# Decoder layers on one Trainium2 core: a new order of TensorE's work in two cross attentions, and a normalisation moved from GpSimd to VectorE

## The chip, the cores and the metric

The kernel runs on one core of a Trainium2 chip. The metric is the device time of one execution in microseconds (us); lower is better. The core's engines are TensorE (PE in the profile, its weight loads PEld), VectorE (DVE), ScalarE (ACT), GpSimd (POOL) and SyncE (SP), which issues the DMAs.

## The reference

Two decoder layers work on x of 16 batches x 56 tokens x 512 features. Each layer is a self-attention, a cross attention to a context of 1500 tokens per batch, and a feed-forward part, each followed by a residual sum and a layer norm. There are 32 heads of 16 features; in the cross attentions 4 query heads share one of 8 key heads. The second layer's self-attention is causal and its cross attention has one mask of 56 x 1500 for all batches. What the change touches is this:

```python
# cross attention, both layers; the mask in the second one only
scores = jnp.einsum('bghnd,bgsd->bghns', query, key) / D_HEAD ** 0.5
scores = jnp.where(mask, scores, jnp.finfo(scores.dtype).min)
attention = jax.nn.softmax(scores, axis=-1)
out = jnp.einsum('bghns,bgsd->bghnd', attention, value)
# second self-attention
attn = jax.nn.softmax(scores, axis=-1)
out = jnp.einsum('bkgts,bksd->bkgtd', attn, Vh)
```

## The kernel before

`decoder_kernel` runs five phases one after the other, with a barrier between them: context projection woven with the first self-attention; the first cross attention (`cross_attention(..., 0)`, without mask); the first layer's feed-forward part woven with the second self-attention; the second cross attention (`cross_attention(..., 1)`, `masked`); the last feed-forward part. Waits on semaphores are written by hand, and every engine runs its own list of instructions in order.

**Cross attention.** There are 16 windows, one for each batch, of two halves `h` (4 key heads each). A half goes over the context in `NCH` = 12 steps `k` of 128 tokens (the last one has 92). TensorE's order within a step is written out in `window` (L1470 to L1494) and has three kinds of work:

- `scores` (L1455 to L1468): four products that give two units of 128 tokens x 448 columns in banks `sps`, a ring of `SR` = 3. ScalarE takes the exponential of each unit into `p` (L1529). The scores of step k+1 need a bank that ScalarE frees with the first unit of step k.
- a maxima job (L1395 to L1422), for the next window's softmax: products of queries and 500 keys into one of `MR` = 2 double banks `mps`. VectorE reduces each with one `tensor_reduce` (L1570). There are `NJ` = 11 jobs in a half; jobs 0 to 3, 6 and 7 are of the kind "pair" (128 columns of weights), 8 to 10 "mid" (64), job 4 "one" and job 5 "two" (32). Job n waits until job n-2 is reduced (`m_red`, L1480). In the step of job 4 (`JS`) three transposes follow (L1430, L1434); VectorE then runs `after_transposes` (L1577) and counts the job as reduced at its end. After job 0 VectorE also takes the negated maximum of the half before (L1575).
- sums (`pv_step`, L1438 to L1453): the products of exponentials and values of one chunk of 128 tokens, in `ops`. Chunk 0 of a half waits until ScalarE has copied out the sums of the half before (`output_copy`, L1514), which ScalarE does after the fourth exponential of the half, and after the last chunk of the half before.

In every step TensorE runs the scores, then one job (none in step 11), and in odd steps the sums of two chunks, k-3 and k-2:

```python
if k % 2 == 1:
    for back in (3, 2):
        if k >= back:
            pv_step(o, i, u, h, k - back)
```

Without a mask the operands of scores and jobs have 50 and 48 rows, and two products run side by side in two halves of the rows; with the mask they have 106 and 104 rows, and products follow each other. The last window has no jobs, since there is no next window. Ahead of window 0 the 22 jobs of the first window run alone.

**Second self-attention.** In each of its 8 rounds (one tile of 128 tokens) four blocks `r` of 128 x 512 scores go through: VectorE adds the mask, takes the maximum and subtracts it (`mask_and_maximum`, L656), ScalarE takes the exponential (L746), VectorE sums and inverts the sums (`sums`, L666), GpSimd multiplies the block by the inverse (L779, semaphore `n_sb`), and TensorE transposes the block (L553). The steps of the parts are woven by the numbers they `yield`, so each engine's order is fixed: on VectorE `sums(0)` stands ahead of the copy of the transposed x1 (L693), on which the query products wait (L585), and `sums(2)` stands behind the squares of the feed-forward part and `mask_and_maximum(3)`, and ahead of the low half of the queries (L706) and `sums(3)`. On TensorE the transposes of block 2 stand ahead of the down projection (L969) and those of block 3 behind it. In the last round there is no feed-forward part.

Of the kernel before, what the change touches and what calls it, by code (L numbers as in the profile page):

```python
# [10 lines left out]
ALU = mybir.AluOpType  # L11
# [6 lines left out]
CH, NCH = 128, 12  # L18
NP, PT = 500, 3
H, G, J, HD = 32, 8, 4, 16  # L20
SP_ = 64
# [314 lines left out]
class SelfAttention:  # L336
# [271 lines left out]
    def vector_front(self, dve, i):  # L608
        nc, s, L0, bank, chain, at = self.nc, self.s, self.layer == 0, self.bank, self.chain_front, self.front_at
        chain.begin(i)  # L610
        yield at
        if isinstance(i, int) and i == 0:
            if L0:
                dve.wait_ge(self.setup, 1)
            else:
                self.loaded(dve, i, "mask")
                self.prepare_mask(dve)
                dve.wait_ge(s["keep_sb"], 1)
        if not L0:
            yield at + 2  # L620
            dve.wait_ge(s["xT_ps"], i + 1)
            nc.vector.tensor_copy(self.xT[:, :, :], bank[0][:, :].rearrange("p (c t) -> p c t", c=KC)).then_inc(s["xT_sb"], 1)  # L622
        yield at + 5
        self.loaded(dve, i, *(("bq", "bv") if L0 else ("rope",)), "causal")
        dve.wait_ge(s["qk_ps"], i + 1)
        qT = self.qT[:, :, :].rearrange("p a b -> p (a b)")
        if L0:
            for t in range(4):
                last = nc.vector.tensor_scalar(self.qT[:, t, :], bank[1][:, t * 128:(t + 1) * 128],
                                               self.bq[:, t:t + 1], 0.25, ALU.add, ALU.mult)  # L630
            last.then_inc(s["q_sb"], 1)
            dve.wait_ge(s["v_ps"], i + 1)

            def pairs(ap, hh):
                return ap.rearrange("p (m s d) -> p m s d", s=2, d=HD)[:, :, hh, :]
            for hh in range(2):
                last = nc.vector.tensor_tensor(self.vz[:, :, hh, hh * HD:(hh + 1) * HD], pairs(self.v_bank, hh),
                                               pairs(self.bv[:, :], hh), ALU.add)
            last.then_inc(s["v_sb"], 1)
        else:  # L640
            def tab(r, reps):
                return self.rope[:, r, :].unsqueeze(1).to_broadcast([128, reps, SP_])

            def by(ap):
                return ap.rearrange("p (r q) -> p r q", q=SP_)
            rot, k = self.rot, self.kT[:, 0, :]
            chain.link(nc.vector.tensor_tensor(by(rot[:, :]), by(bank[2][:, :]), tab(1, 8), ALU.mult))
            chain.link(nc.vector.tensor_tensor(by(qT), by(bank[1][:, :]), tab(0, 8), ALU.mult))
            nc.vector.tensor_tensor(qT, qT, rot[:, :], ALU.add).then_inc(s["q_sb"], 1)
            dve.wait_ge(s["q_sb"], i + 1)  # L650
            dve.wait_ge(s["v_ps"], i + 1)
            chain.link(nc.vector.tensor_tensor(by(rot[:, 0:128]), by(bank[0][:, 128:256]), tab(3, 2), ALU.mult))
            chain.link(nc.vector.tensor_tensor(by(k), by(bank[0][:, 0:128]), tab(2, 2), ALU.mult))
            nc.vector.tensor_tensor(k, k, rot[:, 0:128], ALU.add).then_inc(s["k_sb"], 1)

        def mask_and_maximum(r):  # L656
            sc = self.sc[:, r, :, :]
            dve.wait_ge(s["s_ps"], 4 * i + r + 1)
            nc.vector.tensor_tensor(sc, self.s_bank[r][:, :].rearrange("p (h k) -> p h k", h=8),
                                    self.causal[:, :].unsqueeze(1).to_broadcast([128, 8, SP_]), ALU.add).then_inc(s["s_add"], 1)  # L660
            dve.wait_ge(s["s_add"], 4 * i + r + 1)
            chain.link(nc.vector.tensor_reduce(self.mx[:, r, :], sc, AX.X, ALU.max))
            nc.vector.tensor_tensor(sc, sc, self.mx[:, r, :].unsqueeze(2).to_broadcast([128, 8, SP_]),
                                    ALU.subtract).then_inc(s["s_sub"], 1)

        def sums(r):  # L666
            dve.wait_ge(s["p_sb"], 4 * i + r + 1)
            chain.link(nc.vector.tensor_reduce(self.sm[:, r, :], self.sc[:, r, :, :], AX.X, ALU.add))
            nc.vector.reciprocal(self.rs[:, r, :], self.sm[:, r, :]).then_inc(s["rs_sb"], 1)

        for r in range(5):
            yield at + 8 + r * self.pace
            if r < 4:
                mask_and_maximum(r)
            if r >= 1:
                sums(r - 1)
        assert chain.k == chain.per_round, (chain.k, chain.per_round)
# [85 lines left out]
    def gpsimd_front(self, pool, i):  # L763
        nc, s, at = self.nc, self.s, self.front_at
        yield at + 6
        self.loaded(pool, i, "parity")
        pool.wait_ge(s["k_sb"], i + 1)
        for hh in range(2):
            last = nc.gpsimd.tensor_scalar(self.kz[:, hh, :, :], self.kT[:, :, :], self.parity[:, hh:hh + 1], None, ALU.mult)
        last.then_inc(s["kz_sb"], 1)  # L770
        if self.layer == 0:
            self.loaded(pool, i, "bo")
            pool.wait_ge(self.x_ready, 16 * i + 16)
            ge(pool, s["y_sb"], i)
            nc.gpsimd.tensor_tensor(self.xr[:, :], self.x[:, :], self.bo[:, :], ALU.add).then_inc(s["xr_sb"], 1)
        for r in range(4):
            yield at + 10.5 + r * self.pace
            pool.wait_ge(s["rs_sb"], 4 * i + r + 1)
            nc.gpsimd.tensor_tensor(self.sc[:, r, :, :], self.sc[:, r, :, :],  # L779
                                    self.rs[:, r, :].unsqueeze(2).to_broadcast([128, 8, SP_]), ALU.mult).then_inc(s["n_sb"], 1)  # L780
# [441 lines left out]
def cross_attention(nc, io, scr, layer):  # L1222
# [8 lines left out]
    NJ, JS = 11, 4  # L1231
    KD = 3 * HD
    with ExitStack() as ctx:
        a = Arena(nc, ctx, f"xa{layer}")
        masked = layer == 1
# [7 lines left out]
        PR, SR, MR = 12, 3, 2  # L1243
# [145 lines left out]
        def _(pe):  # L1389
# [48 lines left out]
            def pv_step(o, i, u, h, k):  # L1438


                if k == 0:
                    if h == 0:
                        pe.wait_ge(v_in[u], 16 * (i + 1))
                    if o > 0:
                        pe.wait_ge(o_sb, o)
                pe.wait_ge(p_sb, 2 * NCH * o + 2 * k + 2)
                n = rows_of(k)
                for c in range(4):
                    r, s = (c // 2, c % 2) if masked else (c % 2, c // 2)
                    unit = 2 * NCH * h + 2 * k + r  # L1450
                    mm = pe.matmul(ops[32 * c:32 * c + 32, 0:QG], v[u][0:n, (k * G + 4 * h + c) * VS:(k * G + 4 * h + c) * VS + 32],  # L1451
                                   p[0:n, unit % PR, s * QG:(s + 1) * QG], start=(k == 0), stop=(k == NCH - 1))
                mm.then_inc(pv, 1)  # L1453
# [16 lines left out]
            def window(w, i, u, first, last):  # L1470
                for h in range(2):
                    o = 2 * w + h
                    it, ut = (i, 1) if u == 0 else (i + 1, 0)
                    for k in range(NCH):
                        scores(w, i, u, h, k)
                        n = 2 * NJ * (w + 1) + (h if last else NJ * h + k)
                        bank = (h if last else NJ * h + k) % MR
                        special = k == JS
                        if (special if last else k < NJ):
                            pe.wait_ge(m_red, n - MR + 1)  # L1480
                            mm = None if last else maximum_job(k, bank, it, ut, h, 2 * w + 2 + h)
                            if special:
                                other = transposes(bank, 1 - h, None if last and h == 1 else o + 1,
                                                   1 - h, None if first and h == 0 else o - 1)
                                mm = mm if other is None else other
                            mm.then_inc(m_ps, 1)
                        if k % 2 == 1:
                            for back in (3, 2):
                                if k >= back:
                                    pv_step(o, i, u, h, k - back)  # L1490
                                elif h == 1:
                                    pv_step(o - 1, i, u, 0, k - back + NCH)
                                elif not first:
                                    pv_step(o - 1, i - (1 - u), 1 - u, 1, k - back + NCH)  # L1494

            for h in range(2):
                for j in range(NJ):
# [245 lines left out]
```

## Time and profile before

| | us |
|---|---|
| median of 3 runs | 2539.88 |
| lowest, highest run | 2538.57, 2540.16 |
| profiled execution | 2538.25 |
| its span, first to last instruction | 2536.5 |
| TensorE busy in the span | 2162.8 (85%) |
| VectorE busy | 1446.3 (57%) |
| ScalarE busy | 1140.6 (45%) |
| GpSimd busy | 130.5 (5%) |

The profile is of one execution; its times are in us from the first instruction. A row of the timeline gives start, length, engine, line, operation, output and inputs, shapes, the number of like instructions merged, and in brackets how long the engine sat idle before it and what ended that. An engine that sits idle but is not awaited by another costs nothing.

### The profile page before, as it was taken

How to read it: one execution, taken by the hardware profiler on the slowest of the kernel's cores; microseconds unless marked ns; L12 is line 12 of the kernel's file. 1: busy time of each engine (PE TensorE's matmuls, PEld its weight loads, DVE VectorE, ACT ScalarE, POOL GpSimd, SP SyncE). 2: the span in 40 equal slices, each digit the busy share in tenths (PEclk: the TensorE clock that was granted, in tenths of full speed). 3: DMA queues.
4: the chain of work that ended last, by engine and by line, in shares of the span. 5: the costliest groups of instructions: out<-in, count | busy, mean ns of one | idle time of the engine just before them, and what ended most of it. 6: DMA issues, size and time to landing. Idle time of an engine off the chain costs nothing. (4 is left out here: it accounts for less than half of the span.)

```text
span 2536.5 us, 53800 instructions
## 1 busy us (share of the span) xinstructions
PE 2162.8 (85%) x22810; PEld 1300.5 (51%) x22810; DVE 1446.3 (57%) x2164; ACT 1140.6 (45%) x2351; POOL 130.5 (5%) x174
## 2 busy tenths in 40 slices
PE   6999999999964888888858888888449999999966
PEld 4666676766741333333336666666314545455433
DVE  4344354344425888888524444444347777777636
ACT  3343343343322888888811111111107777777721
POOL 0011001001000000000000000000000000000000
PEclk9999999999985999999978999998659999999987
DMA  7545465464433333433160010000253333333120
GB/s 266 191 161 177 147 206 157 143 220 135 146 112 76 79 75 82 91 75 84 31 213 9 18 26 19 18 11 11 38 104 59 65 73 73 74 70 68 39 87 29
DMA packets 149735, 238.29 MB, mean 94 GB/s; under 512 B 77480, under 2 KB 91544, under 8 KB 149496
## 3 DMA queue, kind: packets, MB, share of 16 engines
q1 hardware_dynamic: 149496, 234.86, 34.9%
q8 instruction: 179, 2.93, 0.5%
q14 instruction: 60, 0.49, 0.1%
HBM read 151.56 MB, written 79.07 MB: 91 GB/s over the span
## 5 line engine op out<-in xcount | busy, mean ns | idle before, releaser
L1570 DVE TENSOR_REDUCE xa_mxp<-xa_mps 128x2 f32<-128x1000 f32 (+1 forms) x704 | 785.7, 1146 | 221.9 <-PE xa_mps L1412 173.2
L1529 ACT ACTIVATE xa_p<-xa_sps 128x448 f32<-128x448 f32 (+1 forms) x1536 | 750.9, 540 | 347.3 <-PE xa_sps L1465 334.9
L1465 PE MATMUL xa_sps<-xa_qst,xa_kst 50*128 50x224 f16 (+2 forms) x3072 | 357.7, 263 | 68.5 <-ACT xa_p L1529 66.4
L1412 PE MATMUL xa_mps<-xa_kst,xa_qst 48*128 48x500 f16 (+3 forms) x1536 | 296.4, 398 | 102.2 <-DMA xa_kst<-xa_const 91.8
L1451 PE MATMUL xa_ops<-xa_p,xa_v 128*32 128x224 f32 x6144 | 368.5, 358 | 0.0
L1465 PEld LDWEIGHTS xa_sps<-xa_qst,xa_kst 50*128 50x128 f16 (+2 forms) x3072 | 167.3, 98 | 337.7 <-ACT xa_p L1529 301.4
L1451 PEld LDWEIGHTS xa_ops<-xa_p,xa_v 128*32 128x32 f32 x6144 | 163.9, 109 | 156.0 <-issue 53.5
L213 PE MATMUL kv_vps<-kv_whi,kv_clo 128*128 128x256 f16 (+1 forms) x768 | 212.0, 276 | 2.3 <-issue 2.3
L213 PE MATMUL kv_vps<-kv_whi,kv_chi 128*128 128x256 f16 (+1 forms) x768 | 212.4, 276 | 0.3
L213 PE MATMUL kv_vps<-kv_wlo,kv_chi 128*128 128x256 f16 (+1 forms) x768 | 211.9, 276 | 0.0
L285 DVE SCALAR_TENSOR_TENSOR kv_klo<-kv_kps,kv_khi 128x500 f16<-128x500 f32 x96 | 65.2, 679 | 229.3 <-ACT kv_khi L240 229.3
L261 DVE TENSOR_TENSOR kv_clo<-kv_ctx,kv_chi 128x1500 f16<-128x1500 f32 x64 | 110.1, 1721 | 108.0 <-ACT kv_chi L219 107.9
L240 ACT ACTIVATE kv_khi<-kv_kps 128x500 f16<-128x500 f32 x96 | 56.4, 587 | 249.7 <-PE kv_kps L203 248.5
L1412 PEld LDWEIGHTS xa_mps<-xa_kst,xa_qst 48*128 48x128 f16 (+3 forms) x1536 | 81.0, 102 | 160.7 <-issue 120.3
L249 ACT ACTIVATE kv_vout<-kv_vps 128x256 f32<-128x256 f32 x192 | 72.9, 380 | 157.0 <-PE kv_vps L213 156.7
L203 PE MATMUL kv_kps<-kv_chi,kv_whi 128*128 128x500 f16 x384 | 97.5, 376 | 19.4 <-DVE kv_clo L261 18.9
L553 PE MATMUL sa_bank<-sa_ident,sa_sc 128*128 128x128 f32 x256 | 44.1, 300 | 68.0 <-POOL sa_sc L779 67.9
L203 PE MATMUL kv_kps<-kv_chi,kv_wlo 128*128 128x500 f16 x384 | 97.4, 376 | 0.0
L203 PE MATMUL kv_kps<-kv_clo,kv_whi 128*128 128x500 f16 x384 | 96.9, 374 | 0.0
L512 PEld LDWEIGHTS sa_bank<-sa_xT,sa_wq 128*128 128x128 f32 x768 | 90.8, 197 | 5.6 <-issue 3.3
L219 ACT ACTIVATE kv_chi<-kv_ctx 128x1500 f16<-128x1500 f32 x64 | 92.5, 1445 | 1.0 <-DMA kv_ctx<-in_ctxT 1.0
L512 PE MATMUL sa_bank<-sa_xT,sa_wq 128*128 128x128 f32 x768 | 91.1, 280 | 0.8 <-DVE sa_xT L622 0.8
(165 smaller groups left out, 2378.6 us busy)
## 6 DMA issues: line engine op xcount, KB each, us to landing
kv_ctx<-in_ctxT SPq DMA_DIRECT2D x64, 750.0 KB, 9.5
scr_v<-kv_vout SPq DMA_DIRECT2D x32, 824.0 KB
xa_v<-scr_v SPq DMA_DIRECT2D x32, 824.0 KB
scr_k<-kv_khi SPq DMA_DIRECT2D x64, 375.0 KB
xa_kst<-scr_k SPq DMA_DIRECT2D x64, 281.2 KB, 4.1
xa_kst<-scr_k SPq DMA_DIRECT2D x32, 562.5 KB
scr_k<-kv_klo SPq DMA_DIRECT2D x32, 375.0 KB
scr_x<-sa_x SPq DMA_DIRECT2D x16, 256.0 KB
```

Source lines behind the costliest of these rows:

```text
L203: mm = pe.matmul(self.kps[m % self.NB][:, 0:NP], w[:, k, layer * 128:layer * 128 + 128], c[:, k, part * NP:(part + 1) * NP], start=(t == 0 ...
L213: mm = pe.matmul(self.vps[m % self.NB][0:rows, 0:256], c[:, k, m * CH:m * CH + rows], w[:, k, 256:512], start=(t == 0 and k == 0), stop=(t ...
L219: self.nc.scalar.activation(self.chi[u][:, k, :], self.ctx32[:, k, :], ACT.Copy).then_inc(self.hi_done, 1)
L249: nc.scalar.activation(self.vout[0:rows, :, m * G * VS:(m + 1) * G * VS].rearrange("p l (g v) -> p l g v", v=VS)[:, :, :, 0:HD], self.vps[ ...
L261: self.nc.vector.tensor_tensor(self.clo[u][:, k, :], self.ctx32[:, k, :], self.chi[u][:, k, :], ALU.subtract).then_inc(self.lo_done, 1)
L285: self.nc.vector.scalar_tensor_tensor(out=self.klo[:, layer, cols], in0=self.kps[m % self.NB][:, 0:NP], scalar=1.0 / WSCALE, in1=self.khi[ ...
L512: mm = pe.matmul(dst[:, t * 128:(t + 1) * 128], w[:, k, (first + t) * 128:(first + t + 1) * 128], self.xT[:, k, :], start=(k == 0), stop=( ...
L1412: mm = pe.matmul(mps[bank][row:row + n, 512 * r:512 * r + NP], qst[ut][b:b + CR, a0, cols], kst[ut][b:b + CR, a0, keys(part)], start=True, ...
L1451: mm = pe.matmul(ops[32 * c:32 * c + 32, 0:QG], v[u][0:n, (k * G + 4 * h + c) * VS:(k * G + 4 * h + c) * VS + 32], p[0:n, unit % PR, s * Q ...
L1465: mm = pe.matmul(sps[(n + r) % SR][0:rows_of(k), s * QG:(s + 1) * QG], kst[u][b:b + KR, a0, ch], qst[u][b:b + KR, a0, :], start=True, stop ...
L1529: nc.scalar.activation(p[0:rows, n % PR, :], sps[n % SR][0:rows, 0:QP], ACT.Exp).then_inc(p_sb, 1)
L1570: return nc.vector.tensor_reduce(dst, src, AX.X, ALU.max)
```

## The change

It has three parts. In the cross attention without a mask, TensorE runs the sums of one chunk (k-2) in every step instead of two chunks in odd steps; the jobs stay where they were. In the masked one, TensorE runs jobs k and k+1 in even steps and none in odd steps; the sums stay in odd steps. In the second self-attention VectorE multiplies each block by the inverse sums, right behind the reciprocal, and GpSimd no longer does. VectorE's and ScalarE's own lists in the cross attentions do not change.

```diff
--- before.py
+++ after.py
@@ -667,6 +667,10 @@
             dve.wait_ge(s["p_sb"], 4 * i + r + 1)
             chain.link(nc.vector.tensor_reduce(self.sm[:, r, :], self.sc[:, r, :, :], AX.X, ALU.add))
             nc.vector.reciprocal(self.rs[:, r, :], self.sm[:, r, :]).then_inc(s["rs_sb"], 1)
+            if not L0:
+                dve.wait_ge(s["rs_sb"], 4 * i + r + 1)
+                nc.vector.tensor_tensor(self.sc[:, r, :, :], self.sc[:, r, :, :],
+                                        self.rs[:, r, :].unsqueeze(2).to_broadcast([128, 8, SP_]), ALU.mult).then_inc(s["n_sb"], 1)
 
         for r in range(5):
             yield at + 8 + r * self.pace
@@ -773,7 +777,7 @@
             pool.wait_ge(self.x_ready, 16 * i + 16)
             ge(pool, s["y_sb"], i)
             nc.gpsimd.tensor_tensor(self.xr[:, :], self.x[:, :], self.bo[:, :], ALU.add).then_inc(s["xr_sb"], 1)
-        for r in range(4):
+        for r in range(4 if self.layer == 0 else 0):
             yield at + 10.5 + r * self.pace
             pool.wait_ge(s["rs_sb"], 4 * i + r + 1)
             nc.gpsimd.tensor_tensor(self.sc[:, r, :, :], self.sc[:, r, :, :],
@@ -1473,25 +1477,31 @@
                     it, ut = (i, 1) if u == 0 else (i + 1, 0)
                     for k in range(NCH):
                         scores(w, i, u, h, k)
-                        n = 2 * NJ * (w + 1) + (h if last else NJ * h + k)
-                        bank = (h if last else NJ * h + k) % MR
-                        special = k == JS
-                        if (special if last else k < NJ):
+
+
+                        if last:
+                            jobs = (JS,) if k == JS else ()
+                        elif masked:
+                            jobs = range(k, min(k + 2, NJ)) if k % 2 == 0 else ()
+                        else:
+                            jobs = range(k, min(k + 1, NJ))
+                        for j in jobs:
+                            n = 2 * NJ * (w + 1) + (h if last else NJ * h + j)
+                            bank = (h if last else NJ * h + j) % MR
                             pe.wait_ge(m_red, n - MR + 1)
-                            mm = None if last else maximum_job(k, bank, it, ut, h, 2 * w + 2 + h)
-                            if special:
+                            mm = None if last else maximum_job(j, bank, it, ut, h, 2 * w + 2 + h)
+                            if j == JS:
                                 other = transposes(bank, 1 - h, None if last and h == 1 else o + 1,
                                                    1 - h, None if first and h == 0 else o - 1)
                                 mm = mm if other is None else other
                             mm.then_inc(m_ps, 1)
-                        if k % 2 == 1:
-                            for back in (3, 2):
-                                if k >= back:
-                                    pv_step(o, i, u, h, k - back)
-                                elif h == 1:
-                                    pv_step(o - 1, i, u, 0, k - back + NCH)
-                                elif not first:
-                                    pv_step(o - 1, i - (1 - u), 1 - u, 1, k - back + NCH)
+                        for back in ((3, 2) if k % 2 == 1 else ()) if masked else (2,):
+                            if k >= back:
+                                pv_step(o, i, u, h, k - back)
+                            elif h == 1:
+                                pv_step(o - 1, i, u, 0, k - back + NCH)
+                            elif not first:
+                                pv_step(o - 1, i - (1 - u), 1 - u, 1, k - back + NCH)
 
             for h in range(2):
                 for j in range(NJ):
```

## Rows read from the trace of the kernel before

**Rows 1.** Windows: both cross attentions; us, then busy us (x instructions) of PE, PEld, DVE, ACT, POOL
```profile
850.00:1200.00 350.00, 305.51 (x4396) 128.52 (x4392) 308.30 (x384) 287.89 (x601) 11.21 (x48) 1.00 0.37 81
...
1950.00:2350.00 400.00, 398.54 (x4381) 200.41 (x4374) 310.23 (x384) 286.10 (x596) 0.00 (x0) 1.00 0.35 70
```

**Rows 2.** Waits in the first cross attention, 850 to 1200 us: total, times, longest
```profile
PEld xa_sps L1465 <- ACT xa_p L1529: 132.2, 264, 0.8
```

**Rows 3.** Timeline, first cross attention, steps 6, 7 and 9 of a half
```profile
1004.84 0.37 PE L1465 MATMUL xa_sps<-xa_qst,xa_kst 50*128 50x224 f16 x4
...
1005.04 0.38 PE L1412 MATMUL xa_mps<-xa_kst,xa_qst 48*128 48x500 f16 x2
1005.24 1.98 ACT L1529 ACTIVATE xa_p<-xa_sps 128x448 f32<-128x448 f32 x4 [0.61 <-PE xa_sps L1465]
...
1005.84 0.36 PE L1465 MATMUL xa_sps<-xa_qst,xa_kst 50*128 50x224 f16 x4 [0.42 <-ACT xa_p L1529]
...
1006.34 0.96 PE L1451 MATMUL xa_ops<-xa_p,xa_v 128*32 128x224 f32 x16
...
1008.53 0.41 PE L1412 MATMUL xa_mps<-xa_kst,xa_qst 48*64 48x500 f16 x4
...
1008.87 0.96 PE L1451 MATMUL xa_ops<-xa_p,xa_v 128*32 128x224 f32 x16
...
1009.77 0.36 PE L1465 MATMUL xa_sps<-xa_qst,xa_kst 50*128 50x224 f16 x4
```

**Rows 4.** Timeline, the same half: steps 4 and 5, the reductions, the output copy, next half
```profile
1002.20 0.36 PE L1465 MATMUL xa_sps<-xa_qst,xa_kst 50*128 50x224 f16 x4
...
1003.25 0.37 PE L1465 MATMUL xa_sps<-xa_qst,xa_kst 50*128 50x224 f16 x4
...
1004.66 5.64 DVE L1570 TENSOR_REDUCE xa_mxp<-xa_mps 128x2 f32<-128x1000 f32 x5
...
1014.52 0.36 ACT L1520 ACTIVATE xa_osb<-xa_ops 128x224 f32<-128x224 f32 x1 [0.16 <-PE xa_ops L1451]
...
1016.78 0.36 PE L1465 MATMUL xa_sps<-xa_qst,xa_kst 50*128 50x224 f16 x4
```

**Rows 5.** Timeline, last window of the first cross attention: two steps without maxima jobs
```profile
1251.89 0.36 PE L1465 MATMUL xa_sps<-xa_qst,xa_kst 50*128 50x224 f16 x4
...
1254.08 0.36 PE L1465 MATMUL xa_sps<-xa_qst,xa_kst 50*128 50x224 f16 x4
```

**Rows 6.** Timeline, second cross attention, steps 0 and 1 of a half
```profile
2112.60 0.56 PE L1465 MATMUL xa_sps<-xa_qst,xa_kst 106*128 106x224 f16 x4
...
2112.99 0.59 PE L1412 MATMUL xa_mps<-xa_kst,xa_qst 104*128 104x500 f16 x2
...
2113.60 0.56 PE L1465 MATMUL xa_sps<-xa_qst,xa_kst 106*128 106x224 f16 x4
2113.62 1.20 DVE L1570 TENSOR_REDUCE xa_mxp<-xa_mps 128x2 f32<-128x1000 f32 x1 [1.11 <-PE xa_mps L1412]
...
2114.51 0.97 PE L1451 MATMUL xa_ops<-xa_p,xa_v 128*32 128x224 f32 x16
...
2114.82 1.19 DVE L1570 TENSOR_REDUCE xa_mxp<-xa_mps 128x2 f32<-128x1000 f32 x1
...
2115.41 0.56 PE L1465 MATMUL xa_sps<-xa_qst,xa_kst 106*128 106x224 f16 x4
```

**Rows 7.** Timeline, second self-attention: a normalisation, and the last round's queries
```profile
1603.34 0.69 DVE L663 TENSOR_TENSOR sa_sc<-sa_sc,sa_mx 128x512 f32<-128x512 f32 x1
...
1616.38 0.20 DVE L669 RECIPROCAL sa_rs<-sa_sm 128x8 f32<-128x8 f32 x1
...
1616.66 2.44 POOL L779 TENSOR_TENSOR sa_sc<-sa_sc,sa_rs 128x512 f32<-128x512 f32 x2 [10.68 <-DVE sa_rs L669]
...
1618.10 1.12 PE L553 MATMUL sa_bank<-sa_ident,sa_sc 128*128 128x128 f32 x4 [5.50 <-POOL sa_sc L779]
...
1783.83 6.51 PE L585 MATMUL sa_bank<-sa_x1T,sa_wxq 128*128 128x128 f32 x32 [2.32 <-DVE sa_x1T L693]
```

## The prediction

> **What bounds the kernel now.** I read the windows by stage first, then the waits of the cross attentions, then their timeline, one half of 12 steps at a time. In 350 us of the first cross attention TensorE is busy for 305.5, VectorE for 308.3 and ScalarE for 287.9, so none of the three is the bound by itself; in 400 us of the second one TensorE is busy for 398.5 [rows 1]. In the first, weight loads of scores wait 132.2 us for ScalarE's exponentials [rows 2]. The timeline shows how: scores start at 1004.84, ScalarE at 1005.24, the next scores at 1005.84, so a step cannot be shorter than this loop of 0.40 + 0.60 = 1.00 us. TensorE waits 0.42 for it in the even step. In the odd step the sums of two chunks follow, and ScalarE runs dry: it had waited 0.61 when it started in the even step [rows 3]. Two steps cost 2.40 where the loop alone would take 2.00. That is what the first part of the change goes for. A half takes 1016.78 - 1002.20 = 14.58 [rows 4].
>
> **First cross attention.** The same products run in another order, so only TensorE's order and the gaps between kinds of work count. Scores take 0.20 (1004.84 to 1005.04). A pair job streams 500 columns in 0.21 (the second product of two that follow each other: 0.59 - 0.38 [rows 6, 3]), but the sums start 0.30 after it (scores at 1005.84, sums at 1006.34). So a gap of 0.09 stands where the shape of the weights changes from 128 to 32 columns. A block of two chunks takes 0.90 until the next scores (1008.87 to 1009.77). It holds four groups of four products that run side by side: 0.96 less the 0.38 of one, over three, is 0.19 a group. Four groups are 0.76, so 0.14 of the block is again gap and start [rows 3].
>
> The cost of a block of one chunk is in no row. Its lower end is half a block, 0.45; its upper end the whole 0.90, which would mean that the second chunk is free. I take 0.90 less two groups, 0.52, as the groups of one block are evenly spaced. A pair step then takes 0.20 + 0.30 + 0.52 = 1.02, just over the loop. A mid step: 0.30 to the job (one more gap), 0.34 from it to the sums [rows 3], 0.52: 1.16. Step 11 has no job and follows the loop, 1.00. Step 4 took 1.05 without sums and now has a block: 1.57. Step 5 took 1.59 with two chunks and loses one without a new gap, as job 5 has the sums' shape: 1.21 [rows 4].
>
> One wait is new: chunk 0 now stands in step 2, not 3, and needs ScalarE's output copy, which stands behind the fourth exponential. From the start of step 1, ScalarE begins at 0.40 and needs 0.98 for two units (1.98 for four, whose steps are 1.00 apart [rows 3]), so it ends at 1.38. The copy is 0.36 long [rows 4]; I let it overlap the end of the exponential by 0.1, as instructions of ScalarE do. It ends at 1.64, and the sums can start at about 1.69 instead of 1.02 + 0.50 = 1.52. Step 2 takes 1.19. Behind it stand the scores of step 3, which ScalarE awaits.
>
> The half: five pair steps 5.10, step 2 1.19, step 4 1.57, step 5 1.21, three mid steps 3.48, step 11 1.00, together 13.55, or 1.03 less. VectorE is close behind: five reductions in 5.64 (1.11 apart, 1.20 long) [rows 4], while the six steps from 5 to 10 take 6.7 and give it six jobs, so it does not set the pace. Thirty halves gain 30.9. The last window has no jobs, and two steps of it take 2.19 [rows 5] against 2.00 for two loops: twelve pairs, 2.3. **Sum: -33 us.**
>
> **Second cross attention.** Here TensorE is the bound, and only its waits and gaps can go. An even step with one pair job waits for ScalarE: scores 0.39, job 0.42 (two products of 0.21), next scores at 1.00 instead of 0.81; the odd step takes 1.81, of it 0.10 gap ahead of the sums [rows 6]. With two jobs the even step takes 0.39 + 2 x 0.42 = 1.24 and covers the loop, and the odd one 0.39 + 0.10 + 0.90 = 1.39: 2.63 instead of 2.81. Three pairs of steps (0, 2 and 6) gain 0.18 each. Steps 8 and 9 have mid jobs; both in one step save one gap, 0.10. Steps 4 and 5 lose: job 5 comes behind the transposes and ahead of scores, both of another shape, which adds two gaps (0.20) and 0.04 of the block's start. Steps 10 and 11 stay. Per half 0.54 + 0.10 - 0.24 = 0.40, less 0.02 for the wait below. Thirty halves: **-11 us.** The last window has no jobs and stays.
>
> No DMA is added or moved; with a share of 0.37 and 0.35 of the DMA engines [rows 1] I count on loads that still arrive in time for halves a few per cent shorter.
>
> **The added wait.** Job k+1 uses the bank of job k-1, the last of the pair before. Its reduction: the first of the pair starts at 1.02 from the scores, the second 1.20 later with the negated maximum between, and ends at 3.41 [rows 6]. TensorE wants the bank at 2.63 + 0.39 + 0.42 = 3.44. In the other pairs it is 1.11 later instead of 1.20 and the margin 0.12. Sums, next scores and ScalarE stand behind this wait, so each 0.1 over the margin costs nearly 0.1; I take 0.02. Below the margin it costs nothing.
>
> **Second self-attention.** TensorE waits 5.50 us for the transposes of block 2, and GpSimd's product ends that wait: reciprocal at 1616.38, GpSimd at 1616.66, transposes at 1618.10, so 1.72 after the reciprocal. On VectorE the same form takes 0.69 (the subtraction of the maxima, [rows 7]); it can start between 0.20 (the reciprocal's length) and 0.28 (when GpSimd did) after the reciprocal, and with 0.05 to TensorE that makes 0.98. That is 0.74 off the path in each of seven rounds (less in the first). The other three products lie beside TensorE's work: VectorE waits for TensorE behind them, and those of block 3 have the down projection as cover. In the last round that cover is gone: the copy of x1 stands behind the first product, and the query products wait 2.32 for it already [rows 7], so 0.6 to 0.7 go onto the path, and the product of block 2 delays that of block 3 by 0.3 on top of what GpSimd took: +1. GpSimd's queue loses four steps a round and nothing waits behind them; no DMA changes its place in SyncE's queue. **Sum: -4 us**, between -6 and +2.
>
> **Total.** -33 - 11 - 4 = -48 against the profiled execution's 2538.25: 2490. That execution lies 1.6 below the median of the runs, 2539.88, so I forecast 2491 for a median.
>
> **Rivals.**
> - *The shorter blocks cost no gap.* Then all pair steps run at the loop's 1.00, mid steps at 1.09, step 4 at 1.50, step 5 at 1.14: about 13.1, -46 for the stage, 2478 in all. The Trainium skill, page "TensorE: Matmul & The Clock Gate", section "Step-by-step: what each phase is for", says that weight loads are pulled ahead of running products, by which the gaps would vanish. Against it: 0.09 ahead of every block and 0.14 in it [rows 3]. The page "TensorEngine Tiling (Array Packing)", section "Key Properties", says that a change of the tiling mode drains the engine; the trace agrees, with 0.09.
> - *The first stage gains little.* A block of one chunk at 0.65 instead of 0.52 adds 0.13 to 11 steps, 1.4 a half, and eats the gain; nothing in the rows makes it so dear, but the loop and TensorE's step are only 0.02 apart, and waits that alternate between them could cost as much. Then the other parts remain: about 2524.
> - *Pairs that stall, slower than before.* In the second cross attention the second job of a pair waits for VectorE in all four pair steps. The gain of the rest is (33 + 4) / 30 + 0.4 = 1.6 a half, so it turns at 0.40 a step. If the handshake took another 0.63 (job to reduction, 2112.99 to 2113.62 [rows 6]), four steps would lose 2.1 more than the margins leave, 30 x (2.1 - 1.6) = +15: 2555. For it: a margin of 0.03. Against it: a stall in one pair moves the next one later too, and VectorE idles 1.11 ahead of the half's first job.
> - *VectorE's products do not come sooner* (they share its queue with more than I see): 0 for that part, 2495, within the forecast's range.
>
> **How the numbers follow.** The forecast with its own bounds (2480 to 2500) has 0.62, free gaps 0.13, little gain 0.13, stalls 0.06, anything between the last two 0.06. The range takes the first two and half of the third: 2476 to 2518. A difference of 0.2% (5 us) is about what can be told from no change. Faster by more: 0.90; within it: 0.04; slower: 0.06.
>
> **What would show it.** In the first cross attention: halves of 13.5 us, single blocks in every step, sums to scores 0.52, ScalarE's waits for scores nearly gone, step 2 waiting for the output copy. In the second: halves 0.4 shorter, even steps of 1.24 without a wait for ScalarE, hardly any wait for VectorE. In the self-attention: transposes of block 2 about 1.0 behind the reciprocal. I would be wrong if single blocks cost 0.6 or more, or if TensorE waits for reductions in the pairs.

## The result, and the profile after

The changed kernel takes 2500.96 us (median of 4 runs, 2499.77 to 2501.94) against 2540.02 for the kernel before in the same comparison: a ratio of 0.9846 with an interval of 0.9828 to 0.9863. The forecast was 2491 with a range of 2476 to 2518. The profiled spans are 2499.7 and 2536.5, 36.8 apart, where the forecast's sum was 48. Taken from the first to the last scores of each cross attention, the stages give this:

| stage, us | before | after | difference | forecast |
|---|---|---|---|---|
| ahead of the first cross attention | 806.35 | 806.52 | +0.2 | 0 |
| first cross attention | 464.21 | 437.26 | -26.9 | -33 |
| between the two (second self-attention) | 623.58 | 624.10 | +0.5 | -4 |
| second cross attention | 530.82 | 520.07 | -10.7 | -11 |
| behind it | 111.50 | 111.75 | +0.2 | 0 |

Two terms are off: the self-attention, which gave nothing, and the first cross attention, where a fifth is missing. The total lies inside the range all the same, because the term that failed outright was the smallest of the three.

**Both cross attentions.** The windows of the changed kernel, to be read beside [rows 1], with the same columns:

```profile
850.00:1200.00 350.00, 342.16 (x4689) 123.60 (x4688) 325.06 (x412) 304.18 (x642) 12.15 (x52) 1.00 0.40 87
1950.00:2350.00 400.00, 399.99 (x4483) 208.91 (x4480) 318.10 (x391) 294.39 (x614) 0.00 (x0) 1.00 0.36 70
```

TensorE, 305.5 busy of 350 before, is now at 342.2: the first cross attention is now bound by TensorE and the loop with ScalarE together. ScalarE's waits for scores in these 350 us, forecast as nearly gone, went from 54.1 to 34.8. The timeline of the changed kernel shows steps 7, 8 and 9, the end of the half, and steps 2 and 3 of the next one:

```profile
982.03 0.37 PE L1469 MATMUL xa_sps<-xa_qst,xa_kst 50*128 50x224 f16 x4
982.23 0.38 PE L1416 MATMUL xa_mps<-xa_kst,xa_qst 48*128 48x500 f16 x2
982.54 0.59 PE L1455 MATMUL xa_ops<-xa_p,xa_v 128*32 128x224 f32 x8
983.05 0.37 PE L1469 MATMUL xa_sps<-xa_qst,xa_kst 50*128 50x224 f16 x4
983.35 0.41 PE L1416 MATMUL xa_mps<-xa_kst,xa_qst 48*64 48x500 f16 x4
983.69 0.59 PE L1455 MATMUL xa_ops<-xa_p,xa_v 128*32 128x224 f32 x8
984.20 0.36 PE L1469 MATMUL xa_sps<-xa_qst,xa_kst 50*128 50x224 f16 x4
...
986.50 0.39 PE L1469 MATMUL xa_sps<-xa_qst,xa_kst 50*92 50x224 f16 x4
986.82 0.58 PE L1455 MATMUL xa_ops<-xa_p,xa_v 128*32 128x224 f32 x8
986.92 3.09 ACT L1539 ACTIVATE xa_p<-xa_sps 92x448 f32<-92x448 f32 x6 [0.19 <-PE xa_sps L1469]
987.61 0.37 PE L1469 MATMUL xa_sps<-xa_qst,xa_kst 50*128 50x224 f16 x4 [0.20 <-ACT xa_p L1539]
...
989.66 0.37 PE L1469 MATMUL xa_sps<-xa_qst,xa_kst 50*128 50x224 f16 x4
989.90 0.37 ACT L1530 ACTIVATE xa_osb<-xa_ops 128x224 f32<-128x224 f32 x1
990.32 0.16 PEld L1455 LDWEIGHTS xa_ops<-xa_p,xa_v 128*32 128x32 f32 x8 [0.45 <-ACT xa_osb L1530]
990.84 0.37 PE L1469 MATMUL xa_sps<-xa_qst,xa_kst 50*128 50x224 f16 x4
```

The block of one chunk takes 982.54 to 983.05, 0.51, and the pair step 982.03 to 983.05, 1.02, as worked out from [rows 3]. The mid step takes 983.05 to 984.20, 1.15. Step 2 takes 989.66 to 990.84, 1.18 (1.22 in every other half), because the weight load of chunk 0 waits for the output copy of 989.90: the new wait, where it was looked for. Step 11 takes 986.50 to 987.61, 1.11: TensorE waits 0.20 for ScalarE. There ScalarE begins 0.42 behind the scores, and the next scores come 0.69 behind its start, where [rows 3] had 0.40 and 0.60: 1.11 instead of the loop's 1.00.

The second cross attention, timeline of the changed kernel, steps 0 to 5 of a half (compare [rows 6]):

```profile
2066.36 0.56 PE L1469 MATMUL xa_sps<-xa_qst,xa_kst 106*128 106x224 f16 x4
2066.76 1.01 PE L1416 MATMUL xa_mps<-xa_kst,xa_qst 104*128 104x500 f16 x4
2067.60 0.55 PE L1469 MATMUL xa_sps<-xa_qst,xa_kst 106*128 106x224 f16 x4
2068.08 0.97 PE L1455 MATMUL xa_ops<-xa_p,xa_v 128*32 128x224 f32 x16
2068.98 0.56 PE L1469 MATMUL xa_sps<-xa_qst,xa_kst 106*128 106x224 f16 x4
...
2069.83 0.11 PEld L1416 LDWEIGHTS xa_mps<-xa_kst,xa_qst 104*128 104x128 f16 x2 [0.35 <-DVE xa_mxp L1580]
2070.26 0.55 PE L1469 MATMUL xa_sps<-xa_qst,xa_kst 106*128 106x224 f16 x4
...
2071.64 0.56 PE L1469 MATMUL xa_sps<-xa_qst,xa_kst 106*128 106x224 f16 x4
...
2073.41 0.56 PE L1469 MATMUL xa_sps<-xa_qst,xa_kst 106*128 106x224 f16 x4
```

Step 0 takes 1.24 and step 1 1.38 (forecast 1.24 and 1.39). In step 2 the second job's weights wait for VectorE, but the step is only 0.04 longer, 1.28: most of those 0.35 lie beside the product that still runs. Step 4 takes 1.77.

**The second self-attention**, timeline of the changed kernel, to compare with [rows 7]:

```profile
1589.34 0.20 DVE L669 RECIPROCAL sa_rs<-sa_sm 128x8 f32<-128x8 f32 x1
1589.58 0.69 DVE L672 TENSOR_TENSOR sa_sc<-sa_sc,sa_rs 128x512 f32<-128x512 f32 x1
...
1590.33 1.12 PE L553 MATMUL sa_bank<-sa_ident,sa_sc 128*128 128x128 f32 x4 [4.77 <-DVE sa_sc L672]
1591.24 9.20 PE L920 MATMUL ff_bank<-ff_down,ff_hsq 128*128 128x512 f32 x16
...
1601.98 0.27 PE L553 MATMUL sa_bank<-sa_ident,sa_sc 128*128 128x128 f32 x1
```

From the reciprocal to the transposes it is 0.99, 0.73 less than before, and TensorE's wait has shrunk from 5.50 to 4.77. Yet a round, from one copy of the transposed x to the next, still takes 61.41. The windows of the changed kernel over one such round, the end of the wait and what follows it tell why (the column with 1.00 or 0.50 is the granted clock):

```profile
1547.60:1609.01 61.41, 52.38 (x541) 39.67 (x541) 31.23 (x61) 11.27 (x27) 1.42 (x2) 0.92 0.10 19
1585.55:1588.76 3.21, 0.01 (x1) 0.00 (x0) 3.14 (x5) 1.40 (x4) 0.00 (x0) 1.00 0.19 27
1588.76:1595.58 6.82, 5.25 (x10) 2.67 (x11) 3.54 (x7) 1.22 (x2) 0.00 (x0) 0.50 0.41 40
```

And the same round of the kernel before, with its own low stretch:

```profile
1574.94:1636.36 61.42, 51.67 (x541) 39.52 (x542) 28.37 (x57) 11.27 (x27) 5.92 (x6) 0.92 0.10 19
...
1615.39:1622.22 6.83, 4.12 (x8) 2.26 (x9) 2.51 (x6) 1.23 (x2) 2.42 (x2) 0.50 0.43 42
```

In both, TensorE's clock falls to the lower level (0.50, which is 1.2 of 2.4 GHz) while the engine waits, and the stretch is as long in both. With the shorter wait more of it is filled with products: 5.25 instead of 4.12. At half the clock those 1.13 cost 0.56 of the 0.73 won. From the transposes of block 2 to those of block 3 it is 11.65 now (1590.33 to 1601.98) and was 11.09. A second, shorter low stretch comes in every round of both kernels, behind a wait of TensorE of 2.98 for VectorE's `ff_x`; here it is in the windows of the changed kernel, then of the one before:

```profile
1609.23:1612.64 3.41, 3.41 (x5) 1.33 (x4) 0.47 (x1) 0.00 (x0) 0.00 (x0) 0.50 0.00 0
1635.87:1639.28 3.41, 3.41 (x7) 1.59 (x6) 0.88 (x2) 0.00 (x0) 0.00 (x0) 0.50 0.00 0
```

It falls 0.91 behind the first product after that wait now and fell 0.36 behind it before, and from that product to the query projection (L512) it is 5.83 instead of 5.69. Together 0.56 and 0.14 are 0.70 of the 0.73. The last round came about as forecast: its query products wait 3.09 for x1 instead of 2.32, and from its copy of the transposed x to the second cross attention it takes 0.7 longer (forecast 1). So the reading was that the clock took the gain back; whether that was the cause, the experiments had to show.

### The profile page after: what moved, and what is told of

The parts are those of the page before. It is cut to its first block and busy times, and to the rows that moved or that the text cites. A ratio compares the mean times of both kernels' runs of the same rounds, so it can differ in the third digit from the quotient of the medians.

```text
span 2499.7 us, 53800 instructions
## 1 busy us (share of the span) xinstructions
PE 2180.3 (87%) x22810; PEld 1288.3 (52%) x22810; DVE 1465.0 (59%) x2196; ACT 1136.9 (45%) x2351; POOL 94.8 (4%) x142
## 5 line engine op out<-in xcount | busy, mean ns | idle before, releaser
L1455 PE MATMUL xa_ops<-xa_p,xa_v 128*32 128x224 f32 x6144 | 410.5, 362 | 3.7 <-issue 0.4
L1416 PE MATMUL xa_mps<-xa_kst,xa_qst 48*128 48x500 f16 (+3 forms) x1536 | 277.9, 398 | 102.3 <-DMA xa_kst<-xa_const 91.8
L1469 PEld LDWEIGHTS xa_sps<-xa_qst,xa_kst 50*128 50x128 f16 (+2 forms) x3072 | 173.3, 98 | 285.6 <-ACT xa_p L1539 232.9
L1455 PEld LDWEIGHTS xa_ops<-xa_p,xa_v 128*32 128x32 f32 x6144 | 144.0, 109 | 158.0 <-ACT xa_p L1539 68.8
L512 PEld LDWEIGHTS sa_bank<-sa_xT,sa_wq 128*128 128x128 f32 x768 | 91.0, 197 | 5.6 <-issue 3.3
L512 PE MATMUL sa_bank<-sa_xT,sa_wq 128*128 128x128 f32 x768 | 91.2, 280 | 0.8 <-DVE sa_xT L622 0.8
```

Of the source, the lines that this page charges most:

```text
L512: mm = pe.matmul(dst[:, t * 128:(t + 1) * 128], w[:, k, (first + t) * 128:(first + t + 1) * 128], self.xT[:, k, :], start=(k == 0), stop=( ...
L1416: mm = pe.matmul(mps[bank][row:row + n, 512 * r:512 * r + NP], qst[ut][b:b + CR, a0, cols], kst[ut][b:b + CR, a0, keys(part)], start=True, ...
L1469: mm = pe.matmul(sps[(n + r) % SR][0:rows_of(k), s * QG:(s + 1) * QG], kst[u][b:b + KR, a0, ch], qst[u][b:b + KR, a0, :], start=True, stop ...
```

## Experiments

**The three parts alone.** Each of the three is in the kernel by itself, the other two are as before. The diffs stand against the changed kernel.

*Only the normalisation on VectorE:*

```diff
-jobs = range(k, min(k + 2, NJ)) if k % 2 == 0 else ()
+jobs = range(k, min(k + 1, NJ))
...
-for back in ((3, 2) if k % 2 == 1 else ()) if masked else (2,):
+for back in (3, 2) if k % 2 == 1 else ():
```

> The kernel before with VectorE's normalisation in the second self-attention alone. Theory A (the forecast): the wait for the transposes of block 2 is 0.73 us shorter in seven rounds and the last round loses 1, so 3 to 5 us less than the kernel before. Theory B (given back): the wait is 0.73 shorter, but the products behind it run that much longer at the lower granted clock and the round stays at 61.4 us; the time is that of the kernel before within 1.5 us.

Measured: 2538.9 against 2539.15, ratio 1.0002 with an interval of 0.9992 to 1.0011; the wait is 4.77 and the rounds are 61.4. That interval is -2.0 to +2.8 us: the forecast's -4 is excluded, with the two other parts absent.

*Only the first cross attention* (the two hunks of the normalisation are undone too):

```diff
-jobs = range(k, min(k + 2, NJ)) if k % 2 == 0 else ()
+jobs = range(k, min(k + 1, NJ))
```

> The kernel before with the first cross attention's new order alone (the sums of one chunk in every step). Theory A (the parts add up, as the traces of before and after show them): halves of 13.6 instead of 14.6 us, the stage 27 us shorter, total 25 to 29 less. Rival (the stages take time from each other through the clock or the loads): under 20 or over 34.

Measured: 2506.66, ratio 0.9871 (0.9854 to 0.9888); the stage takes 436.36, 27.8 less than before, and a half 13.66. By its median the kernel is 32 below the one before, more than the 25 to 29 expected; its profiled execution, the slowest of four, has a span 27.8 shorter.

*Only the second cross attention* (the two hunks of the normalisation are undone too):

```diff
-for back in ((3, 2) if k % 2 == 1 else ()) if masked else (2,):
+for back in (3, 2) if k % 2 == 1 else ():
```

> The kernel before with the second cross attention's new order alone (two maxima jobs in even steps). Theory A (the parts add up): halves of 16.3 instead of 16.75 us, 11 us less (9 to 13). Rival: under 6 or over 16.

Measured: 2526.77, ratio 0.9956 (0.9940 to 0.9973); the stage takes 520.06 and a half 16.32. By the stages the three parts add up to the change: -27.8, -10.8 and nothing.

**The normalisation, and a delay put back.** The kernel before with the normalisation on VectorE, and two products of 0.7 us, whose result nobody reads, ahead of the one of block 2 (against that kernel; the count of VectorE's chain, raised by two, is left out):

```diff
+for _ in range(2 if r == 2 else 0):
+    chain.link(nc.vector.tensor_tensor(self.rot[:, :], self.qT[:, :, :].rearrange("p a b -> p (a b)"),
+                                       self.qT[:, :, :].rearrange("p a b -> p (a b)"), ALU.mult))
```

> The kernel before with VectorE's normalisation in the second self-attention, and two more products of 128 x 512 (unused) ahead of that of block 2. The wait for its transposes grows by 1.4 us, to about 6.2, longer than with GpSimd (5.5). Theory A (a wait on the path is worth its length): rounds 1.4 us longer than with the normalisation alone, the stage 10 us longer. Theory B (given back at the lower clock): the products behind the wait then run sooner at the full clock, rounds stay at 61.4 us and the stage changes by under 2 us, unless a round no longer fits and all of them get several us longer at once.

Measured: 2548.71 in one run, 11 over the kernel before on the same chip and, by spans, 10 over the first experiment. That total is the number of the theory that every delay counts. The trace says otherwise. Its transposes of block 2 (timeline), and its windows over a round and over the low stretch:

```profile
1626.00 1.11 PE L553 MATMUL sa_bank<-sa_ident,sa_sc 128*128 128x128 f32 x4 [6.22 <-DVE sa_sc L675]
```

```profile
1582.58:1644.05 61.47, 51.00 (x541) 39.56 (x541) 32.60 (x63) 11.27 (x27) 1.41 (x2) 0.92 0.10 19
1622.20:1629.04 6.84, 3.04 (x7) 1.91 (x8) 5.66 (x11) 1.23 (x2) 0.00 (x0) 0.50 0.22 29
```

The wait is 1.45 longer than in the first experiment, and this round and the two after it still take 61.5. Only 3.04 of products are left in the low stretch. Wait plus half of the products at the low clock is 6.22 + 1.52 = 7.74 here, 5.50 + 2.06 = 7.56 before and 4.77 + 2.63 = 7.40 after: the wait moves by 1.45 in all, the sum by 0.34, and the second low stretch makes up for that (5.51 here, 5.69 and 5.83 in the other two). The extra 10 lie elsewhere: 4.5 in the seven rounds with a next one, of which the first four take 59.6, 62.5, 62.2 and 61.6 until they settle (57.4, 60.9, 61.3 and 61.4 in the first experiment), 3.2 in the last round and behind it, and 2.1 in the first cross attention, which the edit doesn't touch; of these parts no run shows the cause. So each theory holds for a part: the steady rounds are the clock's, the total is not.

**Work in the wait.** If the low clock comes from TensorE's standing idle, the wait may stay and TensorE only has to be kept at work in it. The changed kernel, with transposes of the identity that nobody reads:

```diff
+if not L0 and r == 2:
+    pe.wait_ge(s["pT_sb"], 4 * i + 1)
+    for n in range(36):
+        pe.transpose(self.pT_bank[r][:, n % 4 * 128:(n % 4 + 1) * 128], ident[:, :], ident[:, :])
 pe.wait_ge(s["n_sb"], 4 * i + r + 1)
```

> The changed kernel, with 36 transposes of the identity (whose result nobody reads) in TensorE's wait for block 2 of the second self-attention: 36 x 0.109 = 3.9 us of the 4.77 at the full clock. The wait itself is as long as before: the transposes of block 2 still need VectorE's product. Theory A (the round is set by where the transposes of block 2 start and by nothing else of that wait): rounds stay 61.4, the total at 2501, or a little over if the added transposes run at the low clock. Theory B (the low clock behind the wait follows from TensorE standing idle in it): the stretch of 6.83 us at a granted clock of 0.5 goes, the 5.25 us of products in it take half as long, rounds come to 58.8, seven of them give 18 us: about 2483.

Measured: 2477.72, ratio 0.9763 (0.9747 to 0.9779), 23 us below the changed kernel's 2500.96 (22 by the stage between the two cross attentions, 602.35 against 624.10), by work that computes nothing. Its timeline of TensorE:

```profile
1577.06 4.09 PE L549 MATMUL sa_bank<-sa_ident 128*128 128x128 f32 x36
1581.99 0.66 PE L557 MATMUL sa_bank<-sa_ident,sa_sc 128*128 128x128 f32 x4 [0.84 <-DVE sa_sc L676]
1582.49 7.03 PE L924 MATMUL ff_bank<-ff_down,ff_hsq 128*128 128x512 f32 x16
1589.36 1.88 PE L924 MATMUL ff_bank<-ff_fc,ff_moe 128*128 128x512 f32 x4
1591.07 0.60 PE L557 MATMUL sa_bank<-sa_ident,sa_sc 128*128 128x128 f32 x4
```

and its windows, the round and the stretch behind the wait:

```profile
1540.29:1598.56 58.27, 53.17 (x577) 42.59 (x577) 31.24 (x62) 11.28 (x27) 1.41 (x2) 0.97 0.10 20
...
1581.20:1588.00 6.80, 6.00 (x17) 2.98 (x18) 2.80 (x6) 0.60 (x1) 0.00 (x0) 1.00 0.36 34
```

The transposes of block 2 are not sooner: they start 5.37 behind those of block 1 in both kernels (1576.62 to 1581.99, and 1584.96 to 1590.33). But the clock behind them is granted in full, the down projection takes 7.03 instead of 9.20, and the transposes of block 3 come 9.08 after those of block 2 instead of 11.65. The 2.57 are about half of the 5.25 us of products. This round is 3.14 shorter in all; the other 0.57 is the second low stretch, which lies partly in the wait for `ff_x` here (5.26 from that wait to the query projection). It stays in every round, which is why the granted clock is 0.97, and rounds behind the first take 58.3 to 59.4, as it is 6.8 long and not 3.4 in some of them. This shows that the low clock behind the wait was the cost, and TensorE's idleness in it the reason.

The Trainium skill, page "TensorE: Matmul & The Clock Gate", section "HAM oscillation — how this bites in real kernels", describes a kernel in which a wait in every tile lets the clock fall, so that each next tile begins at the low one. This trace agrees: 0.50 behind the wait in every round, 1.00 with the wait filled.

**No wait.** The changed kernel, with the transposes of block 2 (and ScalarE's copy of them) behind the down projection:

```diff
-yield at + 7.6 + (r + 2) * self.pace
+yield at + 7.6 + (r + 2) * self.pace + (1.2 if not L0 and r == 2 else 0)
...
-yield at + 8.2 + r * self.pace
+yield at + 8.2 + r * self.pace + (1.1 if not L0 and r == 4 else 0)
```

> The changed kernel, with the transposes of block 2 of the second self-attention moved behind the down and routed products on TensorE (and ScalarE's copy of them behind its copy of the down product). TensorE then waits only for the squares, some 1.1 us instead of 4.8 in seven rounds. Theory A (a wait on the path is worth its length, at whatever clock): about 3.7 us a round, 26 less than the changed kernel. Theory B (the long wait also costs the clock): the 6.8 us stretch at the lower clock behind it goes too, half of the 5.3 us that lie in products, so about 6 us a round and 40 to 46 less. Rival (the wait only moves, to the transposes of blocks 2 and 3 or to ScalarE's copies): within 8 us of the changed kernel.

Measured: 2447.04, ratio 0.9642 (0.9627 to 0.9656), 54 below the changed kernel (52 by the stage between the two cross attentions), more than was expected; the 26 of the theory that a wait is worth its length are excluded. The round is 54.59 and the granted clock over it 0.97 (windows):

```profile
1519.16:1573.75 54.59, 49.52 (x541) 38.76 (x541) 31.24 (x62) 11.16 (x27) 1.41 (x2) 0.97 0.11 22
```

The wait and the low clock behind it together were 4.77 + 2.63 = 7.40 a round. A wait of 1.25 for the squares, which lay hidden in the old wait, has come up ahead of the down projection, so 6.15 of it are won. The round is 6.82 shorter: most of the rest comes from the wait for `ff_x`, 2.48 instead of 2.98, and from the second low stretch (5.5 instead of 5.83).

**Variants of the order.** *The first cross attention with pairs of jobs in even steps and two chunks in odd ones, as the second has it:*

```diff
-elif masked:
+else:
     jobs = range(k, min(k + 2, NJ)) if k % 2 == 0 else ()
-else:
-    jobs = range(k, min(k + 1, NJ))
...
-for back in ((3, 2) if k % 2 == 1 else ()) if masked else (2,):
+for back in (3, 2) if k % 2 == 1 else ():
```

> The changed kernel, with the masked order in the unmasked cross attention too: two jobs in even steps, the sums of two chunks in odd ones. Theory A (loop of 1.00 and gaps): even steps 1.00, odd ones 1.19, steps 4 and 5 2.8, so halves of 13.8 to 14.1 (13.64 with single sums), 5 to 14 us more than the changed kernel. Rival (pairs stall on VectorE's two banks): halves of 15 or more.

Measured: 2514.91 in one run, halves of 14.11, so 13 to 14 above the changed kernel and still 0.47 a half below the order before. Where it is lost is seen in the timeline, at the second job of a pair:

```profile
972.31 0.38 PE L1416 MATMUL xa_mps<-xa_kst,xa_qst 48*128 48x500 f16 x2 [0.34 <-DVE xa_mxp L1578]
```

The stall on VectorE, a rival of the forecast for the masked stage, costs more here: steps 2 and 6 take 1.10 and 1.14 where the loop has 1.00, against 0.04 in the masked stage.

*The second cross attention with a job and one chunk in every step, as the first has it:*

```diff
-jobs = range(k, min(k + 2, NJ)) if k % 2 == 0 else ()
+jobs = range(k, min(k + 1, NJ))
...
-for back in ((3, 2) if k % 2 == 1 else ()) if masked else (2,):
+for back in (2,):
```

> The changed kernel, with the unmasked order in the masked cross attention too: one job and the sums of one chunk in every step. Theory A (gaps and blocks as priced, 0.52 for a block of one chunk): steps of 1.43 with pair jobs and 1.56 with mid jobs, halves of 17.4, some 29 us more than the changed kernel and 18 more than with the order of before in this stage. Rival (blocks of one chunk cost half of two): halves of 16.6 or less.

Measured: 2528.99 in one run, halves of 17.48 against 16.32. Two pair steps take 2.86 where 1.24 + 1.38 = 2.62 stood: in a stage bound by TensorE each additional change between kinds of work is paid, here 0.24 for the two steps. The last window shows the other side: it has no jobs, steps of single chunks take 1.00 and 1.01 there where 1.00 and 1.38 stood, and its two halves take 24.50 instead of 27.59. With single chunks in that window alone the changed kernel could gain about 3 us by this estimate; no run has that.

*Job 5 of the second cross attention in step 5:*

```diff
-jobs = range(k, min(k + 2, NJ)) if k % 2 == 0 else ()
+jobs = (k,) if k in (JS, JS + 1) else range(k, min(k + 2, NJ)) if k % 2 == 0 else ()
```

> The changed kernel, with job 5 of the masked cross attention back in step 5, between scores and sums; the other pairs stay. Theory A (a gap stands wherever the shape of the weights changes): steps 4 and 5 go from 3.15 back to 2.9 us, a half from 16.32 to 16.1, some 7 us less than the changed kernel. Rival (the steps cost what VectorE's reductions cost): halves of 16.3 as they are.

Measured: 2497.82 in one run, halves of 16.24 instead of 16.32, 1.7 us for the stage and less than expected. Steps 4 and 5 do win 0.24 (1.14 + 1.77 against 1.77 + 1.38), but step 6 goes from 1.24 to 1.40. Its timeline shows the second job of that pair waiting for the reduction of job 5's bank, now later:

```profile
2073.78 0.11 PEld L1416 LDWEIGHTS xa_mps<-xa_kst,xa_qst 104*128 104x128 f16 x2 [0.47 <-DVE xa_mxp L1580]
```

*Both, job 5 in step 5 and no wait for block 2:*

> The kernel with the transposes of block 2 behind the down projection, and job 5 of the second cross attention back in step 5. If the two add up: the second cross attention 1.7 us shorter, as in the run with job 5 alone (518.4 against 520.1), rounds of 54.6 in the self-attention, and a median of 2445. If the stages disturb each other, the self-attention's rounds differ from 54.6 or the cross attention's halves from 16.24.

Measured: 2446.1, ratio 0.9641 (0.9627 to 0.9656), with rounds of 54.6 and halves of 16.24. The two add up by their rows, but by medians it can't be told from the version without job 5's move, 2447.04. Those two are the fastest kernels here.

## Why the prediction was right or wrong

- **First cross attention, -33 forecast, -26.9 measured: the mechanism held, the size was off in three places.** A half went from 14.58 to 13.66 (13.63 and 13.68 in turn) instead of 13.55. The pair steps, steps 2, 4 and 5 and the mid steps came within 0.03 of their terms; step 11, put at the loop's 1.00, takes 1.11. Over 29 halves that is about 3 us. In the last window step 11 takes 1.11 too, beside other steps without a job at 1.00, so the missing job isn't the reason. What sets the step apart is its chunk of 92 tokens; why that lengthens the loop stays open. The last window was put at 2.3 and gave 1.2: two of its steps in each half, those of the output copy and of the transposes, take 1.17 to 1.25 and not 1.00. And the first half, counted with a gain of 1.0, took 1.2 more, 17.21 against 16.04. The order need not be the reason: with the old order kept, in the run with the second cross attention alone, it took 17.42, and in the other runs with the new order 15.16 to 17.25. The granted clock in this half was 0.78 before, 0.69 after and 0.71 in that run.
- **Second cross attention, -11 forecast, -10.7 measured.** Halves of 16.32 against a forecast of 16.37 (16.75 less 0.38), with 1.24 and 1.38 in the pairs, and 0.23 lost in steps 4 and 5 (forecast 0.24). The first half came 1.5 longer here too and took back what the others gave beyond the forecast. In the runs with pairs of jobs it took 16.77 to 19.53, in those with the old order 17.39 to 17.86, so whether the pairs cost something there stays open. The pairs do wait for VectorE, by 0.04 and not by the 0.63 of the rival that ended slower.
- **Second self-attention, -4 forecast, +0.5 measured: this step failed.** Its first half was right: 0.99 from the reciprocal to the transposes (forecast 0.98), 0.73 less wait (forecast 0.74). The step from there, that 0.74 off the wait is 0.74 off the round, was wrong: the seven rounds gave 0.3 in all instead of 5.2. What TensorE gained in the wait it lost behind it at the low clock, 0.56 in the first low stretch of a round and 0.14 in the second. The forecast's rival for a gain of nothing there, that VectorE's products come no sooner, named another cause, and that cause is refuted. The low stretch stood in the trace of before, in the granted clock of the windows behind the wait, and was not read.
- **The rivals.** That shorter blocks cost no gap is refuted by the mid steps, 1.15 where that rival had 1.09, and by the 0.24 that two steps of single blocks cost in the second cross attention. The Trainium skill, page "TensorE: Matmul & The Clock Gate", section "Step-by-step: what each phase is for", says that weight loads are pulled ahead of running products when their row groups don't conflict or the background weight buffer takes them; the gaps of these rows don't vanish by it. That the first stage gains little, with a block of 0.65, is refuted by the block's 0.51.

## What to carry to other kernels

A wait of TensorE that comes back in every round, and behind which the clock falls, costs its length and also the products that run at the low clock behind it; a shorter wait may give nothing, as here. Without the wait the round lost 6.82 us where the wait was 4.77, and with work in the wait, which then stays as long, it lost 2.0 to 3.1. So read the granted clock behind each recurring wait before pricing what shortens it. Order follows the bound: where the loop with ScalarE is the bound, the same work in small pieces in every step wins; where TensorE is, fewer changes between kinds of work win.

## What was not expected of the hardware

The round of the second self-attention kept its length, 61.41 to 61.47 in steady rounds, with waits of 4.77, 5.50 and 6.22 us, and the low stretch its 6.8. In the changed kernel that stretch begins at 1527.31, 1588.75 and 1650.19, 61.44 apart, and in the kernel before at the same distance; the rounds settle at nearly that length, and no run shows why. And 36 transposes that nobody reads, 4.1 us of TensorE in each round, made the kernel 22 to 23 us faster than the same kernel without them.
